# Decoder block: value product right behind the scores, queries behind the first two transposes

### Which function is being tuned?

```python
x = _layernorm(x + _L0_attn_ref(x, ...))                       # linear attention
# cross attention, per batch and head:
q = (x @ Wq.T + bq);  k = concat(side @ Wk.T + bk, ctx @ Wgk.T + bgk);  v = the same with Wv, Wgv
att = softmax(where(mask, -inf, q @ k.T * scale))               # 256 x 333
x = _layernorm(x + (att @ v) @ Wo.T + bo)
x = _layernorm(x + _L0_ffn_ref(x, ...))                        # top-1 router, 8 experts of capacity 512
```

### Which lines change?

The value product of pair j-1 moves directly behind the scores of pair j, and its result goes into the second half of the bank `proj` instead of `score[0]`. The queries' product moves behind the first two transposes, the keys' product behind the output product. The wait for `o_ready` moves from the scores to the queries, the value product waits for the copy of the keys (both share the bank `proj`). ACT's copies follow the new order, and the rounding of x1 in interval 6 moves behind the queries' copy.

```diff
--- before.py
+++ after.py
@@ -693,7 +693,6 @@
 
             def scores(p, j):
                 wait(pe, masked_ready, STEPS * p + 4 * j)
-                wait(pe, o_ready, PAIRS * p + j - 1)
                 pe.wait_ge(k_ready, PAIRS * p + j + 1)
                 pe.wait_ge(q_ready, PAIRS * p + j + 1)
                 pe.wait_ge(gk_loaded[j % RING], 16 * (PAIRS // RING * p + j // RING + 1))
@@ -709,6 +708,7 @@
                                   k_s[half(i), j % RING, :], start=True, stop=True).then_inc(score_full, 1)
 
             def queries(b, j):
+                wait(pe, o_ready, PAIRS * b + j - 1)
                 pe.wait_ge(k_ready, PAIRS * b + j + 1)
                 multiply(proj[:, 0:S], part(wq, slice(j * P, j * P + P)), x1_t, KC).then_inc(q_full, 1)
 
@@ -737,11 +737,12 @@
                     pe.wait_ge(v_ready, value_at(b, 3 if j else 2))
                     pe.wait_ge(gv_loaded[1 if j else 0], 16 * b + 16)
                 pe.wait_ge(prob_t_ready, STEPS * b + 4 * j + 4)
+                pe.wait_ge(k_ready, min(PAIRS * b + j + 3, PAIRS * B) if isinstance(b, int) else PAIRS * b + j + 3)
                 for k in range(3):
                     rows = KT_TILES[k]
                     for i in range(2):
                         h = 2 * j + i
-                        mm = pe.matmul(score[0][half(i), 0:S], v_s[0:rows, k, h * DK:h * DK + DK],
+                        mm = pe.matmul(proj[half(i), S:2 * S], v_s[0:rows, k, h * DK:h * DK + DK],
                                        prob_t[0:rows, i, k, :], start=(k == 0), stop=(k == 2))
                 mm.then_inc(out_full, 1)
 
@@ -834,16 +835,7 @@
                 for j in range(PAIRS):
                     if attend:
                         scores(p, j)
-                    if j < PAIRS - 1 and attend:
-                        queries(p, j + 1)
-                    if j == PAIRS - 1 and front:
-                        pe.wait_ge(x1_split, p + 2)
-                        queries(p + 1, 0)
-                    if attend:
-                        pe.wait_ge(masked_ready, STEPS * p + 4 * j + 1)
                     if j == 0 and route:
-                        if not attend:
-                            pe.wait_ge(o_ready, PAIRS * p - 1)
                         weighted_values(p - 1, PAIRS - 1)
                     if j > 0 and attend:
                         weighted_values(p, j - 1)
@@ -851,16 +843,21 @@
                     if attend:
                         transposes(p, j, 0)
                         transposes(p, j, 1)
-                    if j < PAIRS - 2 and attend:
-                        keys(p, j + 2)
-                    if j >= PAIRS - 2 and front:
-                        keys(p + 1, j - PAIRS + 2)
+                    if j < PAIRS - 1 and attend:
+                        queries(p, j + 1)
+                    if j == PAIRS - 1 and front:
+                        pe.wait_ge(x1_split, p + 2)
+                        queries(p + 1, 0)
                     if attend:
                         transposes(p, j, 2)
                     if j == 0 and route:
                         output(p - 1, PAIRS - 1)
                     if j > 0 and attend:
                         output(p, j - 1)
+                    if j < PAIRS - 2 and attend:
+                        keys(p, j + 2)
+                    if j >= PAIRS - 2 and front:
+                        keys(p + 1, j - PAIRS + 2)
                     if attend:
                         transposes(p, j, 3)
 
@@ -905,7 +902,11 @@
 
             def round_output(b, j):
                 act.wait_ge(out_full, PAIRS * b + j + 1)
-                act.activation(o_t[0][:, :], score[0][:, 0:S], ACT.Copy).then_inc(o_rounded, 1)
+                act.activation(o_t[0][:, :], proj[:, S:2 * S], ACT.Copy).then_inc(o_rounded, 1)
+
+            def round_x1(n):
+                act.wait_ge(x1_t_full, n + 1)
+                act.activation(flat(x1_t[0]), score[1][:, :], ACT.Copy).then_inc(x1_rounded, 1)
 
             def others(p, j):
                 attend, front, route = parts(p)
@@ -937,8 +938,6 @@
                         act.activation(e_rel[:, :, :], rel[:, :, :], ACT.Exp).then_inc(e_rel_ready, 1)
                     if front:
                         values(n, 0, 2)
-                        act.wait_ge(x1_t_full, n + 1)
-                        act.activation(flat(x1_t[0]), score[1][:, :], ACT.Copy).then_inc(x1_rounded, 1)
                 if j == 7 and front:
                     values(n, 2, 1)
 
@@ -963,12 +957,19 @@
                     if attend:
                         copy_transposed(p, j, 0)
                         copy_transposed(p, j, 1)
+                    if j < PAIRS - 1 and attend:
+                        queries(p, j + 1)
+                    if j == PAIRS - 1 and front:
+                        queries(p + 1, 0)
+                    if j == 6 and front:
+                        round_x1(p + 1)
+                    if attend:
+                        copy_transposed(p, j, 2)
                     if j < PAIRS - 2 and attend:
                         keys(p, j + 2)
                     if j >= PAIRS - 2 and front:
                         keys(p + 1, j - PAIRS + 2)
                     if attend:
-                        copy_transposed(p, j, 2)
                         copy_transposed(p, j, 3)
 
             act.wait_ge(pool_zeros, 2)
@@ -1018,7 +1019,7 @@
 
             def output_rest(b, j):
                 dve.wait_ge(o_rounded, PAIRS * b + j + 1)
-                dve.tensor_tensor(o_t[1][:, :], score[0][:, 0:S], plain(o_t[0][:, :]), ALU.subtract
+                dve.tensor_tensor(o_t[1][:, :], proj[:, S:2 * S], plain(o_t[0][:, :]), ALU.subtract
                                   ).then_inc(o_ready, 1)
 
             def feature(n, i, ps, dst, link):
```

### What does the profiler show before the change?

One profiled execution on the slowest core, in us unless ns is written; L12 is line 12 of the kernel. 1 busy time (PEld: TensorE's weight loads), 2 busy tenths in 40 slices (PEclk: granted clock), 3 DMA queues, 4 the chain that ended last, 5 costly groups with the idle time before them and its releaser, 6 DMA issues. The chain is left out here.

```text
span 2745.9 us, 65663 instructions
## 1 busy us (share of the span) xinstructions
PE 2553.2 (93%) x17680; PEld 2018.1 (73%) x17680; DVE 1703.4 (62%) x6410; ACT 1692.0 (62%) x4624; POOL 1430.1 (52%) x1429
## 2 busy tenths in 40 slices
PE   7979999999999999999999999999999999869920
PEld 6867777777777777777777777777777777659920
DVE  3336666666666666666666666666666666535556
ACT  3336666666666666666666666666666666546623
POOL 1135555555555566655555555566555555400057
PEclk9989999999999999999999999999999999979965
DMA  7531111111111111111111111111111110043156
GB/s 260 206 108 41 45 44 44 44 40 43 43 42 43 42 43 43 42 41 39 41 41 41 41 41 41 40 41 41 41 41 40 40 38 28 14 165 138 62 156 219
DMA packets 132896, 178.37 MB, mean 65 GB/s; under 512 B 56117, under 2 KB 79040, under 8 KB 130670
## 3 DMA queue, kind: packets, MB, share of 16 engines
q1 hardware_dynamic: 119790, 155.30, 17.8%
q0 software_dynamic: 6144, 12.37, 1.5%
q10 hardware_dynamic: 6912, 10.10, 1.0%
HBM read 128.38 MB, written 53.74 MB: 66 GB/s over the span
## 5 line engine op out<-in xcount | busy, mean ns | idle before, releaser
L1241 POOL TENSOR_SCALAR prob<-prob,inv_total 128x333 f32<-128x333 f32 x512 | 593.6, 1159 | 773.0 <-DVE inv_total L1011 773.0
L1005 DVE CUSTOM_DVE_ANT_0 masked<-score,mask_add 128x333 f32<-128x333 f32 x1024 | 475.7, 502 | 579.0 <-PE score L708 564.7
L895 ACT ACTIVATE prob<-masked,low 128x333 f32<-128x333 f32 x1024 | 576.0, 565 | 257.2 <-DVE low L1005 257.2
L902 ACT ACTIVATE prob_t<-prt 128x384 f32<-128x384 f32 x1024 | 475.9, 494 | 277.1 <-PE prt L731 275.2
L731 PE MATMUL prt<-consts,prob 128*128 128x128 f32 x3072 | 466.3, 274 | 2.2 <-POOL prob L1241 1.8
L744 PE MATMUL score<-prob_t,v_s 128*64 128x256 f32 (+1 forms) x3072 | 388.6, 387 | 1.0 <-ACT prob_t L902 0.7
L731 PEld LDWEIGHTS prt<-consts,prob 128*128 128x128 f32 x3072 | 355.0, 141 | 25.6 <-issue 3.1
L708 PE MATMUL score<-k_s,q_s 64*128 64x333 f32 x2048 | 361.3, 469 | 0.0
L1215 POOL TENSOR_SCALAR mask_add<-mask_in 128x1024 bf16<-128x1024 uint8 x256 | 272.6, 1065 | 21.6
L744 PEld LDWEIGHTS score<-prob_t,v_s 128*64 128x64 f32 (+1 forms) x3072 | 198.1, 136 | 109.8 <-issue 0.9
L1016 DVE TENSOR_SCALAR prob<-prob,inv_total 128x333 f32<-128x333 f32 x512 | 237.5, 464 | 18.1
(11 more groups left out here) (197 smaller groups left out, 5817.7 us busy)
## 6 DMA issues: line engine op xcount, KB each, us to landing
mask_in<-in_mask SPq DMA_DIRECT2D x128, 256.0 KB, 2.7
v_s<-gv_dram SPq DMA_DIRECT2D x64, 154.0 KB
k_s<-gk_dram SPq DMA_DIRECT2D x256, 38.5 KB, 1.7
gk_dram<-gk_out ACTq DMA_DIRECT2D x40, 231.0 KB, 3.9
gv_dram<-gv_out SPq DMA_DIRECT2D x16, 512.0 KB, 3.2
x_t_in<-in_x_t SPq DMA_DIRECT2D x32, 256.0 KB, 2.6
f_t_in<-in_f_t SPq DMA_DIRECT2D x32, 256.0 KB, 3.9
x_in<-in_x SPq DMA_DIRECT2D x32, 256.0 KB, 3.7
```

Of the source, the lines that this page charges most:

```text
L895: act.activation(prob[:, m, 0:NK], masked[:, m, :], ACT.Exp, bias=low[:, c:c + 1], scale=-1.0, accum_out=total[:, c:c + 1]).then_inc(prob_ ...
L902: act.activation(prob_t[:, i, :, t * P:t * P + P], prt[m % 2][:, 0:PW].rearrange("p (k q) -> p k q", k=3), ACT.Copy).then_inc(prob_t_ready, 1)
L1005: dve.tensor_tensor_reduce(masked[:, m, :], score[m][:, 0:NK], mask_add[:, c % (4 * RING), :], -SCALE, 3e38, ALU.add, ALU.min, low[:, c:c ...
L1241: pool.tensor_scalar(prob[:, m, 0:NK], prob[:, m, 0:NK], inv_total[:, c:c + 1], None, ALU.mult).then_inc(pool_weighted, 1)
```

### How fast was the old version?

| | |
|---|---|
| time, median of 3 | 2749.13 us (2744.77 to 2749.61) |
| profiled execution, own time | 2747.69 us |
| its span | 2745.9 us |
| TensorE matmul busy | 2553.2 us (93%) |
| TensorE weight loads busy | 2018.1 us (73%) |
| DVE busy | 1703.4 us (62%) |
| ACT busy | 1692.0 us (62%) |
| POOL busy | 1430.1 us (52%) |
| PE busy, 300 to 1300 us | 999.88 us of 1000 |
| granted TensorE clock there | 1.00 of full speed |

### What was predicted before the run?

The prediction took TensorE to bound the attention stage; interval changes of 0.9 + 1.4 + 0.85 + 1.15 - 0.6 gave +3.7 us a batch, about +113 us over 31 batches. It forecast 2858 us, 8 in 10 between 2800 and 2890.

### Did it help?

The edit cost 5.1% of the run time.

The changed kernel takes 2886.70 us (median of 4, 2882.52 to 2890.16) against 2747.13 us before (median of 4): ratio 1.0508, 95% interval 1.0495 to 1.0521, slower by 139.6 us.

The account below looks back on a forecast made before the run.

Parts of the forecast that it names:

- the sum: Added time per attention batch: 0.9 + 1.4 + 0.85 + 1.15 - 0.6 = +3.7 us; 31 batches, about +113 us.
- TensorE was the pace: Attention stage: TensorE has no idle time from 300 to 1300 us; DVE, ACT and POOL are busy about 60 to 67%.
- The tail behind the subtraction: TensorE's queries, third transpose, output, keys and fourth transpose follow DVE's subtraction: 3.05 us, 3.1 with the semaphore.
- The subtraction would come 0.45 us sooner in intervals 1 to 3: ACT's queries copy (0.45 us) leaves the path of the last two exponentials, so DVE's subtraction ends that much earlier.
- Where the queries wait: Intervals 1, 2, 3 and 6 lengthen by 0.9, 1.4, 0.85 and 1.15 us through the wait for DVE's subtraction.
- Intervals 4 and 5: The subtraction ends at 5.2 us, well before the second transpose, so these intervals shrink by 0.2 us each.
- Intervals 7 and 0 were to give back 0.2 us together: Attention batch, intervals 7 and 0: their length changes by 0.2 us together, counted as a saving.
- The last step of the sum: Whole attention stage: +3.7 us a batch over 31 batches was put at about +113 us, for 2858 us.
- The strongest way to the other side: DVE reaches its subtraction much earlier, no interval waits, each of 256 gives 0.15 us: about 2710 us; faster had chance 0.05.

### Why was the prediction right?

The forecast was slower, 2858 us within 2800 to 2890; measured were 2886.7 us, 3.3 us below the upper end. The mechanism was the forecast one, but several terms of the sum were off, and together they left it too low. The main cause of the measured 139.6 us is the new wait: the queries' product must wait for DVE's subtraction of the same interval, because its bank now also holds what the subtraction reads, and the rest of TensorE's interval stands behind the queries. In a kernel with the order of the change but the value product's result back in a score bank, where the queries need no such wait, adding it took the time from 2799.95 to 2916.18 us, 116.2 us more, and the idle time ahead of the queries from 0.0 to 94.9 us. A batch is worked through in eight intervals, 0 to 7, one for each pair of heads, each read from the start of its scores to the start of the next ones.

- **TensorE was the pace, so any new wait on it would count.** Right: it was busy for 999.88 us of 1000 before and 936.08 us after, with the same number of matmuls, and the queries' product has 140.9 us of idle time ahead of it. The Trainium skill, page "Perfetto Trace Analysis", section "Identifying Performance Opportunities", reads a gap that repeats for a stretch on the engine that should be saturated as a possible lack of SBUF or PSUM. The traces agree here: the gaps of 0.98 and 1.58 us in intervals 1 and 2 exist because value product and queries share one PSUM bank, and with the result in another bank and without the wait the idle time ahead of the queries is 0.0 us.
- **The tail behind the subtraction (queries, third transpose, output, keys and fourth transpose) was put at 3.1 us.** Right: 2.98 us from the start of the queries to the next scores, and 0.05 us from the subtraction's end to that start.
- **The subtraction would come 0.45 us sooner in intervals 1 to 3, since ACT's copy of the queries no longer stands ahead of two exponentials.** The direction was right, the size too large: it came 0.28, 0.26 and 0.34 us sooner (7.41, 7.56 and 5.49 us behind the first scores for 7.69, 7.82 and 5.83). That made these three intervals 0.11 to 0.19 us longer each than the sum had them; the shorter tail, 3.04 us from the subtraction's end to the next scores for 3.1, gave a part of it back.
- **Where the queries wait.** The forecast had them wait in intervals 1, 2, 3 and 6, and in no other. These are the four with idle time. Change in length forecast for them: +0.9, +1.4, +0.85, +1.15 us; measured +1.00, +1.49, +0.86, +1.08. Intervals 4 and 5: -0.2 forecast, -0.19 and -0.20 measured.
- **Intervals 7 and 0 were to give back 0.2 us together.** Wrong: they cost 0.19 us. Interval 0 (8.01 to 8.08 us) is held by the subtraction too: it ends at 4.97 us, the queries start 0.13 us later and the tail takes 2.98. The queries' first matmul starts 0.28 us behind the start of the last transpose's; with the value product's result in another bank and no wait it starts 0.03 us behind. Because the ends of matmuls are modelled, this doesn't show as idle time (0.01 us). Interval 7 puts a router product into the fourth score bank, and now gets there before the mask has read it (0.24 us idle in each, "PE score L828 <- DVE low L1006"); it goes from 8.45 to 8.57 us. With this the batch costs 4.23 us instead of 3.7.
- **What the sum had left out is how different the last batch is.** The 30 batches with all pieces cost 128.1 us together and the first one 0.8 us, but the last one 10.8 us (68.07 us for 57.31, from its first to its last scores). In it TensorE has no linear attention of a next batch to fill intervals 1 and 2: it stood idle there for 1.74 and 2.16 us before, and for 3.33 and 3.86 us after, and these two intervals alone cost 3.78 and 3.74 us. Behind the waits of 2.13 and 2.65 us ahead of the queries the granted clock was at 0.50, the lower of its two levels (1.2 instead of 2.4 GHz), and the tail took 5.42 and 5.41 us instead of 2.98; by these rows the clock is 2.44 + 2.43 = 4.9 us of the time of this batch. The Trainium skill, page "TensorE: Matmul & The Clock Gate", section "What's actually happening", has the array at 1.2 GHz after idling and at 2.4 GHz after sustained work; the trace agrees, with 1.00 granted before the first of these waits and 0.50 behind it. The lower level isn't new in this batch, though: before the change the granted clock was 0.57 from 2355 to 2359 us, behind a wait of 1.85 us. One earlier interval of the changed kernel shows it too: interval 2 of the third batch took 12.32 us instead of 10.60, with 0.77 granted from 350 to 355 us.
- **The last step of the sum doesn't come out.** 31 batches at 3.7 us are 114.7 us, not 113, and on the time before, 2749.13 us, they give 2864 us, not 2858. By itself this moved the forecast 6 us away from the measured time.
- **The strongest way to the other side was that the subtraction would come early by itself.** It didn't. With the router pieces moved behind it on DVE, though, it ended 4.88, 5.01 and 4.89 us behind the first scores in intervals 1 to 3, and the same order on TensorE went from 139.6 us slower to 17.8 us faster than the kernel before (2731.24 us, ratio 0.9938, 0.9921 to 0.9954). The forecast's 2710 us for that case was too low, because intervals 0, 3 and 7 stay at or above their old length (8.07, 7.92 and 8.57 us) and only five of eight shrink.

Stretches of the last batch in the changed kernel, around the wait in interval 1 (start and end, length, busy us and instructions of PE, PEld, DVE, ACT and POOL, then the granted clock, 1.00 being full), one stretch of it in the kernel before, and the changed kernel's queries behind the wait, which follow each other at 0.21 us where the steady part has 0.12:

```profile
2466.00:2470.00 4.00, 3.23 (x25) 1.68 (x23) 2.45 (x13) 2.75 (x9) 0.84 (x1) 1.00 0.06 10
2470.00:2473.00 3.00, 0.84 (x6) 0.64 (x6) 2.74 (x10) 1.53 (x5) 2.81 (x4) 0.84 0.00 0
2473.00:2476.00 3.00, 2.59 (x12) 2.59 (x13) 0.35 (x2) 0.74 (x2) 0.34 (x1) 0.50 0.28 87
2476.00:2479.00 3.00, 3.00 (x16) 2.67 (x17) 0.00 (x0) 0.68 (x3) 0.00 (x0) 0.52 0.00 0
```

```profile
2355.00:2359.00 4.00, 4.00 (x19) 2.36 (x17) 1.65 (x8) 1.64 (x5) 0.03 (x1) 0.57 0.00 0
```

```profile
2473.41 0.58 PE L642 MATMUL proj<-x_t_hi,wq_hi 128*128 128x256 f32 x1 [2.13 <-DVE o_t_lo L1022]
2473.79 0.41 PE L642 MATMUL proj<-x_t_lo,wq_hi 128*128 128x256 f32 x1
2474.00 0.41 PE L642 MATMUL proj<-x_t_hi,wq_lo 128*128 128x256 f32 x1
2474.22 0.41 PE L642 MATMUL proj<-x_t_hi,wq_hi 128*128 128x256 f32 x1
```

### What carries over to other kernels?

When two results share a PSUM bank, the producer of one inherits the wait for the reader of the other. Look up, per interval, when that reader ends behind the interval's start, add the work that now stands behind it on the engine that sets the pace, and compare with the interval's length: here, for interval 1, 7.4 + 0.05 + 3.0 us against 9.45. An engine that is only 62% busy, as DVE was, can still be late at one point of its order. Before a block is put behind such a reader, move that reader forward on its own engine; here this took the changed kernel from 2886.7 to 2731.2 us, 155 us less, and the kernel before from 2749.0 to 2746.3 us. Sum the first and last rounds of a pipelined loop by themselves, since an engine with less work there meets the same waits with nothing to fill them.

### What did the runs show of the hardware?

With waits of 0.8 to 1.6 us ahead of the queries in four of every eight intervals the granted clock of the changed kernel was 1.00 from 353 to 1300 us, although TensorE stood idle for 6% of that time. It fell once in the steady part, behind a wait of 1.79 us: 0.50 granted from 349.0 to 352.3 us. In the last batch, where the intervals hold little other work, waits of 2.13 and 2.65 us were followed by stretches at 0.50 and 0.51, and in interval 6 waits of 1.40 and 0.67 us close together by 0.50 from 2523.2 to 2526.4 us. The idle time of an interval alone doesn't tell it: with the value product's result back in a score bank and no wait ahead of the queries, TensorE stood idle for 2.31 and 2.78 us in intervals 1 and 2 of the last batch, in pieces of up to 1.64 us, and 1.00 was granted over all of it. With the router pieces moved behind the subtraction on DVE the changed kernel's last batch had 1.00 granted too, and took 55.7 us where it had taken 68.07.
